# An eight-core gated cross-attention kernel: first loads reordered, a short first index chunk, all engine orders made anew

### What is the reference?

```python
# x, ctx: (16, 128, 256); g_xattn, g_ffn: (2,)
x = x + tanh(g_xattn[0]) * L0_xattn(layernorm(x), ctx, mask, mask, Wq, bq, Wk, bk, Wv, bv)
x = x + tanh(g_ffn[0])   * L0_ffn(layernorm(x), w_r, b_r, w1, b1, w2, b2)
x = x + tanh(g_xattn[1]) * L1_xattn(layernorm(x), ctx, ctx, gamma)
x = x + tanh(g_ffn[1])   * L1_ffn(layernorm(x), lut, gate_idx, up_idx, down_idx)

# L0_xattn: q, k, v = W @ (128 channels) + bias; 16 heads of 8 channels, 256 x 256 masked scores,
#           softmax, times v
# L0_ffn:   scores = x @ w_r; the top half of the rows by score go through gelu(x @ w1 + b1) @ w2 + b2, the others are 0
# L1_xattn: 8 heads of 16 channels, q = layernorm(x), k = v = ctx, softmax, no mask
# L1_ffn:   weights are looked up, w = lut[idx] with a lut of 16 numbers: gate, up (688, 256), down (256, 688)
#           silu(x @ gate.T) * (x @ up.T) @ down.T
```

### What was edited?

- The 1,376 columns of the first weight were cut into 512, 512 and 352; now 352 comes first, then 512 and 512.
- SyncE issued mrow, x of batch 0, context of batch 1, x of batch 1, tables, four small loads (beside), negs, and the value weight (first[:, SOON_N:WV_END]). Now: mrow, x of batch 0, negs, tables, the four small loads, context of batch 1, x of batch 1, the value weight.
- GpSimd issues the second index chunk right behind the first one.
- VectorE sets the tile of zeros for the zero matmuls first; 12 such matmuls instead of 16 stand at the head of TensorE's list, and 13 instead of 9 later.
- The lists of all four engines are new.

```diff
@@ -73,7 +73,9 @@
 
 
 DOWN_COLUMNS = (OC - 1) * T + T // 2
-CHUNKS = [(w, c, min(512, n - c)) for w, n in ((0, 2 * INTER), (1, 2 * INTER), (2, DOWN_COLUMNS)) for c in range(0, n, 512)]
+SHORT = 2 * INTER % 512
+CHUNKS = ([(0, 0, SHORT)] + [(0, c, 512) for c in range(SHORT, 2 * INTER, 512)]
+          + [(w, c, min(512, n - c)) for w, n in ((1, 2 * INTER), (2, DOWN_COLUMNS)) for c in range(0, n, 512)])
 NC = len(CHUNKS)
 
 
@@ -117,45 +119,44 @@
 
 ORDER = {
     "pe": """
-        warm.0.0@7 warm.1.0@7 warm.2.0@7 warm.3.0@7 warm.4.0@7 warm.5.0@7 warm.6.0@7 warm.7.0@7 warm.8.0@7 warm.9.0@7 warm.10.0@7 warm.11.0@7 warm.12.0@7
-        warm.13.0@7 warm.14.0@7 warm.15.0@7 spread.0.0@0 spread.1.0@1 projk.0.0@2 projk.1.0@0 val0.0.0@1 projq.0.0@2 val0.1.0@0 projq.1.0@1 warm.100.0@3
-        warm.101.0@3 selq0.0.0@2 selq0.0.1@0 warm.102.0@3 selk0.0.0@3 selk0.0.1@4 lut.0.0@2 maxp0.0.0@6 selk0.1.0@0 maxp0.0.1@4 selk0.1.1@3 maxp0.0.2@6
-        lut.0.1 maxp0.0.3@4 lut.0.2 maxp0.0.4@6 lut.0.3 maxp0.0.5@4 warm.103.0@0 warm.104.0@0 lut.1.0@3 turn0.0.0@2 maxp0.0.6@6 selq0.1.0@1 selq0.1.1@0
-        maxp0.0.7@4 expp0.0.0@0 expp0.0.1@6 warm.105.0@2 warm.106.0@2 warm.107.0@2 warm.108.0@2 maxp0.1.0@4 maxp0.1.1@0 lut.1.1 turn0.0.1@2 expp0.0.2@6
...
-        pvd0.1.2 lut.3.1 lut.3.2 turnx1.0.0@2 pvv0.1.3 pvd0.1.3 rank.0.0@0 up0.0.0@2 up0.0.1 up0.0.2@4 up0.0.3 up0.0.4@1 up0.0.5 up0.0.6@3 up0.0.7 down0.0.0@2
-        down0.0.1 down0.0.2 down0.0.3 down0.0.4 down0.0.5 turnx1.1.0@3 down0.0.6 down0.0.7 up0.1.0@3 up0.1.1 up0.1.2@4 up0.1.3 up0.1.4@0 up0.1.5 up0.1.6@1
-        up0.1.7 rank.1.0@4 down0.1.0@3 down0.1.1 down0.1.2 down0.1.3 down0.1.4 down0.1.5 down0.1.6 down0.1.7 selq1.0.0@4 selq1.0.1@2 lut.3.3 maxp1.0.0@6
...
+        warm.0.0@7 warm.1.0@7 warm.2.0@7 warm.3.0@7 warm.4.0@7 warm.5.0@7 warm.6.0@7 warm.7.0@7 warm.8.0@7 warm.9.0@7 warm.10.0@7 warm.11.0@7 spread.0.0@0
+        spread.1.0@1 projk.0.0@0 warm.100.0@2 warm.101.0@2 warm.102.0@2 warm.103.0@2 warm.104.0@2 warm.105.0@2 warm.106.0@2 projq.0.0@0 warm.107.0@2
+        selk0.0.0@1 selk0.0.1@2 projk.1.0@3 val0.1.0@1 val0.0.0@4 selq0.0.0@0 selq0.0.1@2 lut.0.0@5 maxp0.0.0@6 lut.0.1 projq.1.0@0 maxp0.0.1@2 maxp0.0.2@6
+        lut.0.2 lut.0.3 maxp0.0.3@2 selq0.1.0@0 selq0.1.1@4 maxp0.0.4@6 lut.1.0@0 maxp0.0.5@2 warm.108.0@4 warm.109.0@4 warm.110.0@4 warm.111.0@4 maxp0.0.6@6
+        turn0.0.0@4 maxp0.0.7@2 warm.112.0@1 expp0.0.0@4 selk0.1.0@1 selk0.1.1@6 expp0.0.1@4 expp0.0.2@2 turn0.0.1@1 expp0.0.3@6 lut.1.1 maxp0.1.0@4
...
+        pvv0.1.0@4 pvd0.1.0 maxp0.1.6@2 pvv0.1.1 maxp0.1.7@6 pvd0.1.1 turnx1.0.0@5 lut.3.0@2 lut.3.1 up0.0.0@5 up0.0.1 turn0.1.1@3 up0.0.2@6 up0.0.3 up0.0.4@7
+        expp0.1.4@0 up0.0.5 down0.0.0@3 up0.0.6@5 up0.0.7 rank.0.0@6 lut.3.2 down0.0.1 down0.0.2 expp0.1.5@6 down0.0.3 down0.0.4 down0.0.5 down0.0.6
+        expp0.1.6@0 down0.0.7 expp0.1.7@6 pvv0.1.2 pvd0.1.2 pvv0.1.3 pvd0.1.3 lut.3.3 lut.4.0@3 selq1.0.0@5 lut.4.1 lut.4.2 selq1.0.1@4 maxp1.0.0@0
+        maxp1.0.1@6 lut.4.3 lut.5.0@5 maxp1.0.2@0 turnx1.1.0@2 maxp1.0.3@6 up0.1.0@2 up0.1.1 up0.1.2@4 up0.1.3 up0.1.4@0 up0.1.5 up0.1.6@1 up0.1.7 turn1.0.0@6
...
     "act": """
-        load.0.0 placek.0.0 placeq.0.0 placek.0.1 gates.0.0 placek.0.2 takemrow.0.0 placeq.0.1 placeq.0.2 takemrow.1.0 khigh.0.0 value0.0.0 khigh.1.0
-        qhigh0.0.0 value0.1.0 mask.0.0 evq0.0.0 evk0.0.0 evq0.0.1 evk0.0.1 qhigh0.1.0 evk0.1.0 mask.0.3 evk0.1.1 mask.1.0 place.0.0 mask.1.3 evq0.1.0 evq0.1.1
-        mask.2.0 expp0.0.0 expp0.0.1 k1high.0.0 expp0.0.2 expp0.0.3 expp0.0.4 expp0.0.5 expp0.0.6 expp0.0.7 mask.2.3 expp0.1.0 expp0.1.1 place.1.0 expp0.1.2
-        k1high.1.0 expp0.1.3 mask.3.0 expp0.1.4 expp0.1.5 mask.3.3 expp0.1.6 expp0.1.7 mask.4.0 takex1.0.0 place.2.0 gelu.0.0 gelu.0.1 gelu.0.2 gelu.0.3
-        gelu.0.4 gelu.0.5 gelu.0.6 gelu.0.7 takex1.1.0 gelu.1.0 gelu.1.1 gelu.1.2 gelu.1.3 gelu.1.4 gelu.1.5 gelu.1.6 qhigh1.0.0 gelu.1.7 evq1.0.0 evq1.0.1
-        mask.4.3 mask.5.0 qhigh1.1.0 place.3.0 mask.5.3 place.4.0 evq1.1.0 evq1.1.1 expp1.0.0 expp1.0.1 mask.6.0 expp1.0.2 expp1.0.3 mask.6.3 mask.7.0
-        expp1.1.0 expp1.1.1 mask.7.3 expp1.1.2 expp1.1.3 mask.8.0 takex3.0.0 mask.8.3 place.5.0 place.6.0 place.7.0 silu.0.0 silu.0.1 place.8.0 silu.0.2
-        silu.0.3 silu.0.4 silu.0.5 takex3.1.0 silu.1.0 silu.1.1 silu.1.2 silu.1.3 silu.1.4 silu.1.5""",
+        load.0.0 gates.0.0 placeq.0.0 placeq.0.1 placeq.0.2 takemrow.0.0 placek.0.0 placek.0.1 placek.0.2 takemrow.1.0 khigh.0.0 qhigh0.0.0 evk0.0.0 evk0.0.1
+        mask.0.0 evq0.0.0 value0.0.0 evq0.0.1 mask.0.3 qhigh0.1.0 mask.1.0 evq0.1.0 evq0.1.1 mask.1.3 value0.1.0 khigh.1.0 place.0.0 k1high.0.0 expp0.0.0
+        evk0.1.0 evk0.1.1 expp0.0.1 expp0.0.2 expp0.0.3 mask.2.0 expp0.0.4 place.1.0 expp0.0.5 mask.2.3 expp0.0.6 expp0.0.7 mask.3.0 expp0.1.0 expp0.1.1
+        expp0.1.2 expp0.1.3 k1high.1.0 place.2.0 mask.3.3 takex1.0.0 mask.4.0 gelu.0.0 gelu.0.1 gelu.0.2 gelu.0.3 gelu.0.4 gelu.0.5 gelu.0.6 gelu.0.7
+        expp0.1.4 expp0.1.5 expp0.1.6 expp0.1.7 qhigh1.0.0 mask.4.3 evq1.0.0 mask.5.0 evq1.0.1 place.3.0 mask.5.3 takex1.1.0 mask.6.0 gelu.1.0 gelu.1.1
+        gelu.1.2 gelu.1.3 gelu.1.4 gelu.1.5 gelu.1.6 gelu.1.7 place.4.0 expp1.0.0 place.5.0 qhigh1.1.0 expp1.0.1 expp1.0.2 evq1.1.0 evq1.1.1 mask.6.3
+        expp1.0.3 mask.7.0 place.6.0 mask.7.3 expp1.1.0 expp1.1.1 mask.8.0 mask.8.3 expp1.1.2 expp1.1.3 takex3.0.0 place.7.0 place.8.0 silu.0.0 silu.0.1
+        silu.0.2 silu.0.3 silu.0.4 silu.0.5 takex3.1.0 silu.1.0 silu.1.1 silu.1.2 silu.1.3 silu.1.4 silu.1.5""",
     "dve": """
-        blanks.0.0 kblank.0.0 ident16.0.0 stats.0.0 stats.1.0 ktake.0.0 scale.0.0 ktake.1.0 ramps.0.0 scale.1.0 negrows.0.0 maskany.0.0 qrest0.0.0
-        negplace.0.0 table.0.0 mask.0.1 negrows.1.0 mask.0.2 maxp0.0.0 maxp0.0.1 maxp0.0.2 maxp0.0.3 maxp0.0.4 shift0.0.0 qrest0.1.0 maxp0.0.5 add0.0.0
-        maxp0.0.6 maxp0.0.7 mask.1.1 shift0.0.1 maxp0.1.0 add0.0.1 maxp0.1.1 mask.1.2 maxp0.1.2 maxp0.1.3 shift0.1.0 mask.2.1 k1split.0.0 mask.2.2 add0.1.0
...
+        blanks.0.0 kblank.0.0 ident16.0.0 stats.0.0 negplace.0.0 negrows.0.0 ramps.0.0 ktake.0.0 scale.0.0 maskany.0.0 table.0.0 qrest0.0.0 stats.1.0
+        ktake.1.0 negrows.1.0 mask.0.1 scale.1.0 maxp0.0.0 mask.0.2 maxp0.0.1 qrest0.1.0 maxp0.0.2 maxp0.0.3 maxp0.0.4 shift0.0.0 maxp0.0.5 add0.0.0 maxp0.0.6
+        maxp0.0.7 shift0.0.1 mask.1.1 add0.0.1 mask.1.2 maxp0.1.0 mask.2.1 k1split.0.0 maxp0.1.1 mask.2.2 maxp0.1.2 maxp0.1.3 shift0.1.0 mask.3.1 add0.1.0
...
     "pool": """
-        qblank.0.0 ident.0.0 idx.0.0 vblank.0.0 pow.0.0 sblank.0.0 pow.1.0 idx.1.0 idx.2.0 sblank.0.1 krest.1.0 ones.0.0 krest.0.0 idx.3.0 place1.0.0 idx.4.0
-        idx.5.0 pow.0.1 idx.6.0 pow.1.1 bias.0.0 pow.0.2 qrest1.0.0 bias.1.0 pow.1.2 idx.7.0 qrest1.1.0 idx.8.0 pow.0.3 pow.1.3""",
+        qblank.0.0 ident.0.0 idx.0.0 idx.1.0 sblank.0.0 pow.0.0 ones.0.0 idx.2.0 krest.0.0 vblank.0.0 sblank.0.1 pow.1.0 idx.3.0 place1.0.0 krest.1.0 idx.4.0
+        idx.5.0 pow.0.1 idx.6.0 bias.0.0 pow.0.2 qrest1.0.0 idx.7.0 pow.1.1 bias.1.0 idx.8.0 pow.1.2 qrest1.1.0 pow.0.3 pow.1.3""",
 }
 
@@ -373,8 +374,8 @@
         def _(sp):
             sp.dma_start(mrow1[:, :, :], a["mrow"].unsqueeze(0)).then_inc(mrow1_loaded, 16)
             sp.dma_start(xin[:, 0, :], a["x"][0]).then_inc(x_loaded[0], 16)
-            sp.dma_start(ctx0[:, 1, :], a["ctx_2048"][1]).then_inc(ctx_loaded[1], 16)
-            sp.dma_start(xin[:, 1, :], a["x"][1]).then_inc(x_loaded[1], 16)
+            sp.wait_ge(blanks_set, 3)
+            sp.dma_start(negs[0:2, :], a["negs"]).then_inc(negs_loaded, 16)
             sp.dma_start(tables[:, :], a["tables"]).then_inc(tables_loaded, 16)
 
             entries = a["tables"][:, TABLES_AT["lut"]]
@@ -382,8 +383,8 @@
             sp.dma_start(beside[64:128, 1, :], entries[0:64, :]).then_inc(beside_loaded, 16)
             sp.dma_start(beside[0:96, 2, :], entries[32:128, :]).then_inc(beside_loaded, 16)
             sp.dma_start(beside[0:64, 3, :], entries[64:128, :]).then_inc(beside_loaded, 16)
-            sp.wait_ge(blanks_set, 3)
-            sp.dma_start(negs[0:2, :], a["negs"]).then_inc(negs_loaded, 16)
+            sp.dma_start(ctx0[:, 1, :], a["ctx_2048"][1]).then_inc(ctx_loaded[1], 16)
+            sp.dma_start(xin[:, 1, :], a["x"][1]).then_inc(x_loaded[1], 16)
             sp.dma_start(first[:, SOON_N:WV_END], a["first"][:, SOON_N:WV_END]).then_inc(wv_loaded, 16)
 
             sp.wait_ge(indices_loaded[1], 16)
@@ -420,7 +421,7 @@
                 L = LAYERS[i]
                 if name == "warm":
 
-                    pe.wait_ge(blanks_set, 2)
+                    pe.wait_ge(blanks_set, 1)
                     mm(free(name, b, k)[:, 0:T], warm[:, 0:128], warm[:, 0:T])
                 elif name == "spread":
 
@@ -605,7 +606,7 @@
 
                     act.dma_start(first[:, 0:SOON_N], a["first"][:, 0:SOON_N]).then_inc(soon_loaded, 16)
                     act.dma_start(ctx0[:, 0, :], a["ctx_2048"][0]).then_inc(ctx_loaded[0], 16)
```

(46 more changed lines are left out.)

### What did one profiled run look like?

One profiled execution on the slowest core, in us unless ns is written; L12 is line 12 of the kernel. 1 busy time (PEld: TensorE's weight loads), 2 busy tenths in 40 slices (PEclk: granted clock), 3 DMA queues, 4 the chain that ended last, 5 costly groups with the idle time before them and its releaser, 6 DMA issues.

```text
span 127.3 us, 3442 instructions; the slowest of 8 cores (126.2 to 127.3 us)
## 1 busy us (share of the span) xinstructions
PE 116.3 (91%) x1359; PEld 78.7 (62%) x1359; DVE 86.7 (68%) x173; ACT 88.1 (69%) x133; POOL 26.5 (21%) x60
## 2 busy tenths in 40 slices
PE   5913999995999999999999999998999999999991
PEld 4603877463445455555598997565555556997980
DVE  5155499999369849898798453899988954651221
ACT  4510899989462996899982443999999899750320
POOL 6972600107010010006006234221000040200000
PEclk9975699999559999999999999999999999999999
DMA  3799999899507537000630000044700000000101
GB/s 99 140 139 129 132 205 178 287 271 215 160 0 107 95 133 118 0 0 5 95 77 0 0 0 0 5 73 91 129 0 8 0 0 8 0 0 5 41 0 41
DMA packets 4886, 9.50 MB, mean 75 GB/s; under 512 B 899, under 2 KB 2949, under 8 KB 4870
## 3 DMA queue, kind: packets, MB, share of 16 engines
q0 software_dynamic: 1296, 4.26, 21.6%
q1 hardware_dynamic: 3286, 4.75, 14.2%
q10 hardware_dynamic: 288, 0.27, 0.7%
HBM read 13.28 MB, written 0.26 MB: 106 GB/s over the span
## 4 chain that ended last, share of the span: by engine, by line
PE 77%; ACT 10%; DMA 4%; SPq 4%; issue 2%; DVE 1%; ACTq 0%
PE psum L406 76%; ACT masks L695 5%; DMA first<-in_first 4%; ACT P L664 2%; ACT QT L637 1%; PE psum L540 1%; SPq L384 1%; ACT QT L639 1%; ACT wu L701 1%; DVE QT L829 1%; SPq L383 0%; SPq L382 0%; DVE att L890 0%; SPq L386 0%; SPq L378 0%
## 5 line engine op out<-in xcount | busy, mean ns | idle before, releaser
L695 ACT ACTIVATE masks<-idx,ramp_at 128x2048 bf16<-128x2048 bf16 (+2 forms) x18 | 32.9, 1840 | 0.5 <-PE psum L406 0.5
L811 DVE TENSOR_REDUCE mx<-psum 128x4 f32<-128x1024 f32 x24 | 28.9, 1221 | 5.6 <-PE psum L406 5.3
L664 ACT ACTIVATE P<-psum 128x1024 f32<-128x1024 f32 x24 | 23.4, 1026 | 7.6 <-PE psum L406 7.6
L406 PE MATMUL psum<-masks,table 128*32 128x512 bf16 (+2 forms) x432 | 25.6, 366 | 0.0
L406 PEld LDWEIGHTS psum<-masks,table 128*32 128x32 bf16 x432 | 10.8, 97 | 8.8 <-issue 0.7
L406 PE MATMUL psum<-P,V 128*32 128x256 f32 x192 | 13.8, 408 | 0.0
L406 PE MATMUL psum<-P,ones 128*32 128x256 f32 x192 | 12.5, 382 | 0.0
L805 DVE TENSOR_SCALAR masks<-idx,tables 128x2048 bf16<-128x2048 bf16 (+2 forms) x18 | 12.1, 697 | 0.0
L406 PE MATMUL psum<-KT,QT 26*128 26x256 f32 (+1 forms) x96 | 10.9, 335 | 1.0 <-ACT P L664 0.8
L941 POOL TENSOR_SCALAR rstd<-mv 128x1 f32<-128x1 f32 x8 | 2.3, 283 | 43.1 <-DVE mv L780 43.0
L938 POOL DMA_DIRECT2D idx<-in_indices x9 | 5.3, 587 | 28.0 <-ACT masks L695 18.2
(11 more groups left out here) (135 smaller groups left out, 187.0 us busy)
## 6 DMA issues: line engine op xcount, KB each, us to landing
idx<-in_indices POOLq DMA_DIRECT2D x6, 512.0 KB, 6.6
w<-in_L_ffn_w SPq DMA_DIRECT2D x2, 1024.0 KB, 11.9
k_raw<-in_k SPq DMA_DIRECT2D x2, 512.0 KB, 4.9
idx<-in_indices POOLq DMA_DIRECT2D x2, 352.0 KB, 7.6
V<-in_v SPq DMA_DIRECT2D x1, 512.0 KB, 14.9
idx<-in_indices POOLq DMA_DIRECT2D x1, 384.0 KB, 4.6
later<-in_later SPq DMA_DIRECT2D x1, 325.0 KB, 5.2
xin<-in_x SPq DMA_DIRECT2D x2, 128.0 KB, 3.7
```

Source lines behind the costliest of these rows:

```text
L406: return nc.tensor.matmul(o, l, r, start=start, stop=stop, skip_group_check=True)
L664: nc.scalar.activation(P[:, n % PAIR_RING, :, :, :].rearrange("p u s t -> p (u s t)"), pair(name, b, k).rearrange("p u t -> p (u t)"), ACT ...
L695: nc.scalar.activation(to, index, ACT.Relu, bias=ramp_at[:, column:column + 1], scale=sign).then_inc(index_masks_ready["act"], 1)
L811: nc.vector.tensor_reduce(mx[i][:, b, 2 * k:2 * k + 2, :], pair(name, b, k).rearrange("p u (s t) -> p u s t", s=HALVES), AX.X, ALU.max, ne ...
```

### How fast was the old version?

| what | value |
|---|---|
| device time, 3 runs | 128.69, 130.56, 130.57 us, median 130.56 us |
| the profiled execution's own time | 129.04 us |
| its span, first to last instruction | 127.3 us (the 8 cores: 126.2 to 127.3) |
| TensorE busy | 116.3 us, 91% |
| ScalarE busy | 88.1 us, 69% |
| VectorE busy | 86.7 us, 68% |
| GpSimd busy | 26.5 us, 21% |
| mean granted TensorE clock of the profiled core | 0.946 |
| DMA | 9.50 MB, mean 75 GB/s |

### What was predicted before the run?

The head was taken as bound by the value weight's load (TensorE idle 4.8 us), with TensorE full from 45 us. Terms 3.2 - 0.5 - 0.3 = 2.4 us off 130.56 gave 128.2 us, range 125.2 to 130.6 us.

### Did it help?

New time over old: 1.0406, so slower.

The changed kernel takes 136.15 us (median of 4 runs, 135.0 to 137.49) against 129.88 us before (4 runs, 128.69 to 130.57). The ratio of the times is 1.0406, 95% interval 1.0246 to 1.0567: slower by about 5 us. The profiled execution took 135.0 us.

What follows compares the result with a forecast made beforehand.

Steps and rivals of the forecast that it cites:

- the value weight only 0.5 us later: Head: the second index chunk, issued ahead of the value weight on full DMA engines, delays that weight by 0.5 us.
- The step on the head: Value weight's landing to first scores: about 3.7 us instead of 6.9 us, with key work in the idle stretch; 3.2 us gained.
- The small tables that the key needs: Head: tables needed before the key is taken no longer stand behind 256 KB and should land in time; no separate size.
- my 2.7 us of gain: Head, up to the first maxima: 3.2 us gained, less 0.5 us for the later value weight.
- what the head gains is carried to the end: After the head: engines nearly full, TensorE full from 45 us, so the head's gain of 3.2 us should reach the end.
- The two more table loads (0.3 us): Batch 1's exponentials: batch 0's gelu makes ScalarE change function twice more, 2.6 us there, 0.3 us counted in the total.
- The way to the other side that I named: Head and exponentials: tables late, TensorE waits as long, table loads cost 2.6 us: 133.2 us; slower by over 2%: 0.11.

### Why was the prediction wrong?

The prediction was 128.2 us, 2.4 us faster than 130.56 us: 3.2 us gained at the head, less 0.5 us for a later load and 0.3 us for two table loads, and all of it carried to the end. The kernel took 136.15 us against 129.88 us.

**The cause of the measured time: the second index chunk, issued 5 us earlier.** GpSimd used to issue it at 8.3 us and now does so right behind the first one, at 3.3 us. With both chunks queued, the index queue held 99.7% of the DMA engines' time from 7 to 11 us and SyncE's queue moved less than 0.01 MB. The context of batch 1 landed 13.4 us after its issue, at 17.9 us, and TensorE stood still for 6.8 us. Moving this chunk forward in the kernel before, and the third one by 1.5 us, made it 4.5% slower (135.72 us). Moving both back in the changed kernel brought it from 4.1% over the kernel before to 1.0% over it (131.25 us); moving only the third chunk back changed nothing (134.75 us).

**The step that failed: the value weight only 0.5 us later.** This weight is the load that TensorE waited for in the kernel before. I had seen that the engines were full and that the second chunk came ahead of it, and put 0.5 us on it without working it out. It landed 11.9 us after its issue at 6.53 us, so at 18.4 us instead of 11.6 us: 6.8 us later. An estimate from the rows would have been closer: the added chunk is 512 KB, and in the full stretch the engines moved 133 GB/s, which makes 3.9 us.

**The load that I left out.** The prediction named the value weight as the last load, but the new order also moves the context and x of batch 1 from before the index chunks to behind four small loads. TensorE wants that context ahead of the value weight. The old order of these loads is no cure, though: in the changed kernel it gave 138.08 us, because a load of 1 KB then took 10.4 us and VectorE waited for it. In both orders it was the last of SyncE's loads that were late while two chunks were under way.

**The step on the head was right in kind, and 3.2 us was too much.** I gave 3.7 us, instead of 6.9 us, from the landing of the value weight to the first scores. The work put into the idle stretch is done there: TensorE was busy for all of the stretch from 7 to 11 us. The small tables that the key needs did land in time, as I had said: its first operations ran from 7.0 us. But with the second and third chunk late, when no load holds the head up, the weight landed at 10.0 us and the first scores began at 16.4 us, so this took 6.4 us. TensorE waited 2.4 us of it for VectorE, which had to make the lookup table first, and a small copy among these steps took 2.54 us instead of 0.16 us while GpSimd filled two tiles. With these chunks late the first maxima did begin at 16.7 to 17.3 us, against 18.6 to 20.3 us before; my 2.7 us of gain would be 16.4 us on the slowest core, about 1 us too good. That it comes so near is luck: the weight landed 1.6 us earlier than before, where I had it 0.5 us later, and that made up for most of what the work behind it took over my 3.7 us.

**The step "what the head gains is carried to the end" did not hold either.** With the second and third chunk late, a core that kept the full clock took 124.6 us against 126.3 us for such a core before: 1.7 us less, though its first maxima began 3.3 us earlier. TensorE was busy 103.6 us behind them, against 101.0 us, as the new lists leave more work behind that point. And the slowest core had a mean clock of 0.945, a busy time of 122.2 us and a span of 129.2 us. In the kernel before, a core with a mean clock of 0.946 was only 1.0 us behind one at full clock (127.3 and 126.3 us), since about half of the low clock fell where TensorE waited for a load. A kernel without that wait has no such stretch, and the slowest of eight cores sets the time. That this took the rest of the gain away is read from the cores of the traces; no run held the clock fixed.

**The two more table loads (0.3 us)** are there, 1.28 us each, at 62.3 and 66.6 us. TensorE worked without a wait from 60 to 70 us. Their own cost was not measured: no run took them out, and at full clock 1.6 us of the head's gain did not reach the end, of which they may be a part.

**The way to the other side that I named was half right.** I gave it 133.2 us, from late tables and the two table loads. It was a late load, but not the tables (they landed after 3.1 us), and it came from the index queue. Of the small loads the four copies of the lookup entries (beside) were late too, until 14.9 us, but TensorE then still waited for the context.

### What carries over to other kernels?

A load's place in its own queue is only half of its landing time: ask what every other queue has under way at that moment, and give the bytes ahead of it at the rate of the full engines (512 KB at 133 GB/s is 3.9 us; the weight came 6.8 us later, so this is the least to count on). Bulk loads that are wanted late should be issued behind the first small loads that the head waits for, even if their issuing engine is free earlier: doing so for two index chunks took the kernel from 136.15 to 131.25 us. And a new order of loads and the lists that use it belong together: with the chunks late, the pair began its first maxima at 16.7 to 17.3 us, the new lists with the old order at 19.9 to 21.1 us. In the time of the whole kernel this difference is not clear of noise.

### What did the runs show of the hardware?

- Two index chunks in GpSimd's queue leave almost no bytes to the other queue: 168 packets with 0.55 MB against 119 packets with less than 0.01 MB in 4 us. A load of 1 KB took 10.4 us beside them, behind four other small loads, and 4.7 us in the same place with one chunk.
- The engines write little while they carry the index chunks: at a share of 1.04 and 1.02 they moved 139 and 154 GB/s, and 302 GB/s at 1.00 from 20 to 25 us, when the weights ran. The chunks are read as int32 and written as bf16, so that more is read than these rates count (over the span 13.28 MB were read from HBM, and 9.50 MB moved by this count). Full engines are no sign of a high rate.
- The mean clock of a core does not tell its cost: at 0.945 a core was 4.6 us behind one at full clock, where TensorE was full in all of the low stretch, and at 0.946 it was 1.0 us behind, where about half of the low stretch fell into a wait.
- A copy of two columns on VectorE took 1.0 to 3.3 us instead of 0.16 us while GpSimd filled two tiles, and ended within 0.04 us of the fills on all eight cores. That the fills are the cause was not tested.
